# The low half of gathered rows subtracted from a copy of the high half in PSUM

### Which function is being tuned?

```
# x (6250, 512) fp32; 100000 edges src -> dst, dst ascending
def _gcn_conv(x, edge_index, W, b):          # edges and a loop at each node
    norm = dinv[src] * dinv[dst]
    out = segment_sum(norm[:, None] * (x @ W)[src], dst, num_segments=N)
    return out + b
def sage_conv(x, src, dst, Wl, Wr, b, n):
    summed = segment_sum(x[src], dst, num_segments=n)
    mean = summed / maximum(cnt, 1.0)[:, None]
    return mean @ Wl.T + x @ Wr.T + b

x = layernorm(x + _gcn_conv(x, edges, W, b) + (t_emb @ Wt + bt))     # layer 0
h = relu(sage_conv(x, src, dst, Wl1, Wr1, b1, n))                    # layer 1
x = layernorm(x + sage_conv(h, src, dst, Wl2, Wr2, b2, n))           # layer 2
```

### What does the change do?

In a split group, ScalarE writes `hi` to SBUF as before and then the rounded rows once more, 512 columns at a time, to two PSUM banks, `high_ps`. VectorE subtracts from there, in two pieces of 512 columns instead of three of 344, 336 and 344; each piece of ScalarE waits until VectorE has read that bank in the split group before. The two banks come from the products: `PR` goes from 3 to 1, `FIN_LAG` from 3 to 2, and `LEAD` from 2 to 1.

```diff
-    PIECES = ((0, 344), (344, 680), (680, CH * D))
-    PR = 3
-    LEAD = 2
-    FIN_LAG = 3
+    LEAD = 1
+    PR = 1
+    FIN_LAG = 2
...
+        high_ps = pb("high_ps", [P, CH * D], fp32)
...
+            return prod_ps[:, :]
...
+            dve.sem_inc(S["low_made"], 1)
+            dve.sem_inc(S["rows_ready"], 1)
...
-                def part(n, cols):
-
-                    rows, high, low = (of.rearrange("p c d -> p (c d)")[:, cols[0]:cols[1]]
-                                       for of in (raw[:, n, :, :], rounded(n), lo[:, n, :, :]))
-                    return v.tensor_tensor(low, rows, high.bitcast(fp32), ALU.subtract)
+                def low_part(n, j, splits):
+
+                    dve.wait_ge(S["high_shown"], splits * CH + (j + 1))
+                    return v.tensor_tensor(lo[:, n, j, :], raw[:, n, j, :], high_ps[:, j * D:(j + 1) * D],
+                                           ALU.subtract)
...
-                            dve.wait_ge(S["hi_ready"], (b - first_block) * len(split) + (hi_base + k + 1))
-                            part(n, PIECES[0])
+                            low_part(n, 0, splits).then_inc(S["low_made"], 1)
                             next(following)
-                            part(n, PIECES[1])
-                            next(following)
-                            part(n, PIECES[2]).then_inc(S["rows_ready"], 1 + unsplit_next)
+                            low_part(n, 1, splits).then_inc(S["rows_ready"], 1)
+                            last = next(following)
...
+                def show_high(n, j):
+
+                    a.activation(high_ps[:, j * D:(j + 1) * D].bitcast(f32r), raw[:, n, j, :],
+                                 ACT.Copy).then_inc(S["high_shown"], 1)
...
                             a.activation(rounded(n), raw[:, n, :, :], ACT.Copy).then_inc(S["hi_ready"], 1)
+                            splits = (b - first_block) * len(split) + (hi_base + split.index(n))
+                            act.wait_ge(S["low_made"], splits + 1)
+                            show_high(n, 0)
+                            act.wait_ge(S["rows_ready"], b * SLOTS + (NG * L + n + 1))
+                            show_high(n, 1)
...
-                        pe.wait_ge(S["rows_ready"], g + (NG * L + 1))
+                        pe.wait_ge(S["rows_ready"], g + (NG * L + 2))
```

More of the change, by code:

```diff
@@ L169, in gnn_resnorm @@
         prod_ps = pb("prod_ps", [P, PR * D], fp32)
+        high_ps = pb("high_ps", [P, CH * D], fp32)
         root_ps = pb("root_ps", [P, D], fp32)
         hist_ps = root_ps
-        tmp_ps = [prod_ps[:, n * D:(n + 1) * D] for n in range(PR)] + [sum_ps[:, 0:D]]
+        tmp_ps = [prod_ps[:, 0:D], high_ps[:, 0:D], high_ps[:, D:2 * D], sum_ps[:, 0:D]]
         names = """edges_copied pad_made dst_loaded x_loaded consts_made oh_ready oh_used hist_done deg_made
@@ L179, in gnn_resnorm @@
             mean_ready squares_made rstd_ready norm_ready x_stored h_stored h_ready x_reloaded idx_copied
-            out_stored ended_ps slot_claimed x_tail_zero""".split()
+            out_stored ended_ps slot_claimed x_tail_zero high_shown low_made""".split()
         names += """order_read order_ps order_known sort_loaded sort_consts sort_oh_made sort_ranked sort_placed
@@ L199, in product @@
         def product(t1):
-            return prod_ps[:, bass.ds((t1 % PR) * D, D)]
+            return prod_ps[:, :]
         def sums_of(L, t1, cols=D):
@@ L631, in groups @@
                         if n in split:
-                            k = split.index(n)
-                            dve.wait_ge(S["hi_ready"], (b - first_block) * len(split) + (hi_base + k + 1))
-                            part(n, PIECES[0])
+                            splits = (b - first_block) * len(split) + (hi_base + split.index(n))
+                            low_part(n, 0, splits).then_inc(S["low_made"], 1)
                             next(following)
-                            part(n, PIECES[1])
-                            next(following)
-                            part(n, PIECES[2]).then_inc(S["rows_ready"], 1 + unsplit_next)
+                            low_part(n, 1, splits).then_inc(S["rows_ready"], 1)
+                            last = next(following)
+                            if unsplit_next:
+                                last.then_inc(S["rows_ready"], 1)
                         else:
```

### Where does the old version spend its time?

One profiled execution on the slowest core, in us unless ns is written; L12 is line 12 of the kernel. 1 busy time (PEld: TensorE's weight loads), 2 busy tenths in 40 slices (PEclk: granted clock), 3 DMA queues, 4 the chain that ended last, 5 costly groups with the idle time before them and its releaser, 6 DMA issues.

```text
span 3415.2 us, 56692 instructions
## 1 busy us (share of the span) xinstructions
PE 2968.2 (87%) x9570; PEld 1635.2 (48%) x9571; DVE 2064.5 (60%) x5753; ACT 1222.8 (36%) x1724; POOL 2420.3 (71%) x2366
## 2 busy tenths in 40 slices
PE   7377889998889979999998889988999989888997
PEld 6233444444445535455544445544545554444554
DVE  8333334447777846666666666654666666666676
ACT  0411111224455533333333444442333334344444
POOL 0277777777777657777777777756777777777774
PEclk9788999999999989999999999998999999999999
DMA  4777777777777667777777777767777777777775
GB/s 169 239 205 207 210 210 220 229 236 224 227 229 234 213 206 225 219 218 220 225 226 214 233 236 237 241 211 215 217 221 214 211 214 213 211 214 212 213 212 161
DMA packets 256856, 742.10 MB, mean 217 GB/s; under 512 B 44188, under 2 KB 45758, under 8 KB 256792
## 3 DMA queue, kind: packets, MB, share of 16 engines
q0 software_dynamic: 187680, 615.14, 61.3%
q10 hardware_dynamic: 57276, 105.62, 8.7%
q1 hardware_dynamic: 11868, 20.99, 1.8%
HBM read 688.67 MB, written 53.71 MB: 217 GB/s over the span
## 4 chain that ended last, share of the span: by engine, by line
PE 52%; issue 16%; DMA 11%; POOL 7%; DVE 5%; ACT 4%; DVEq 3%; ACTq 2%; POOLq 0%; SPq 0%
PE sum_ps L920 29%; PE root_ps L927 10%; DMA raw<-table,idx_ring 9%; PE prod_ps L927 9%; POOL raw L388 7%; DVE raw L618 2%; ACT hi L784 2%; DVE oh L591 1%; PE root_ps L935 1%; PE aggT_ps L900 1%; PE selfT_ps L942 1%; PE sum_ps L888 1%; DVEq L226 1%; DVEq L591 1%; DVEq L220 1%
## 5 line engine op out<-in xcount | busy, mean ns | idle before, releaser
L388 POOL DMA_INDIRECT raw<-table,idx_ring x2346 | 2404.8, 1025 | 867.9 <-issue 688.2
L618 DVE TENSOR_TENSOR raw<-raw,hi 128x344 fp32r<-128x344 f32 (+1 forms) x2358 | 1181.8, 507 | 1013.1 <-ACT hi L784 938.1
L784 ACT ACTIVATE hi<-raw 128x1024 fp32r<-128x1024 f32 x786 | 823.8, 1057 | 1419.2 <-SPq L311 1318.1
L920 PE MATMUL sum_ps<-raw,oh 128*128 128x512 f32 x3132 | 1234.1, 516 | 1.4 <-issue 0.8
L920 PE MATMUL sum_ps<-hi,oh 128*128 128x512 f32 x1572 | 611.4, 471 | 265.3 <-DVE raw L618 236.2
L591 DVE TENSOR_SCALAR oh<-iota_row,tile_base,dst_tab 128x128 fp32r<-128x128 bf16 x2358 | 787.2, 354 | 30.8 <-DMA table<-stage 29.7
L920 PEld LDWEIGHTS sum_ps<-raw,oh 128*128 128x128 f32 x3132 | 617.3, 198 | 361.4 <-issue 265.8
L927 PE MATMUL prod_ps<-W,aggT 128*128 128x512 f32 x1176 | 538.8, 601 | 23.6 <-ACT aggT L709 23.2
L920 PEld LDWEIGHTS sum_ps<-hi,oh 128*128 128x128 f32 x1572 | 273.8, 194 | 473.7 <-issue 451.5
L927 PE MATMUL root_ps<-W,selfT 128*128 128x512 f32 x800 | 407.3, 656 | 0.0
L927 PEld LDWEIGHTS prod_ps<-W,aggT 128*128 128x128 f32 x1176 | 218.5, 191 | 278.2 <-issue 264.1
(11 more groups left out here) (129 smaller groups left out, 1334.2 us busy)
## 6 DMA issues: line engine op xcount, KB each, us to landing
selfbuf<-table ACTq DMA_DIRECT2D x152, 256.0 KB
raw<-table,idx_ring POOLq DMA_INDIRECT x2346, 3.8
table<-stage ACTq DMA_DIRECT2D x7, 1792.0 KB, 6.7
table<-X ACTq DMA_DIRECT2D x49, 256.0 KB
table<-hbuf ACTq DMA_DIRECT2D x49, 256.0 KB, 3.6
X<-table ACTq DMA_DIRECT2D x49, 256.0 KB, 4.7
X<-in_x SPq DMA_DIRECT2D x6, 2048.0 KB
out<-X ACTq DMA_DIRECT2D x48, 256.0 KB
```

The source lines that it names most:

```text
L388: nc.gpsimd.indirect_dma_start(out=raw[:, n, j, :], out_offset=None, in_=tables[L][:, :], in_offset=bass.IndirectOffsetOnAxis(ap=idx_ring[ ...
L618: return v.tensor_tensor(low, rows, high.bitcast(fp32), ALU.subtract)
L784: a.activation(rounded(n), raw[:, n, :, :], ACT.Copy).then_inc(S["hi_ready"], 1)
L920: last = mm(bank, of[:, j, :], half[:, j, :], start=fresh, stop=False, skip_group_check=True)
```

### How fast was the old version?

| | before |
|---|---|
| median of 3 runs | 3422.48 us (3420.01 to 3431.67) |
| profiled execution | 3416.99 us, span 3415.2 us |
| PE (TensorE) busy | 2968.2 us, 87% |
| POOL (GpSimd) busy | 2420.3 us, 71% |
| DVE (VectorE) busy | 2064.5 us, 60% |
| ACT (ScalarE) busy | 1222.8 us, 36% |
| granted TensorE clock | 0.947 of full speed |

### What happened to the run time?

Change in run time: +2.0%.

The kernel became slower: 3487.84 us (median of 8 runs, 3483.79 to 3496.52) against 3422.12 us (8 runs), a ratio of 1.0195 with a 95% interval of 1.0179 to 1.0211. That is 66 us, outside the range that was given.

The account below looks back on a forecast made before the run. GpSimd's gathers and their issue were taken as the pace, 3109 us of a 3415 us span. Half of the 176 us saved was counted lost, 3422 - 88 = 3334 us; predicted 3335 us, 8 in 10 between 3255 and 3440.

Parts of the forecast that it names:

- The gathers: GpSimd's 2346 gathers: from 1025 to about 950 ns once every subtraction reads one operand from PSUM, saving 176 us.
- The instructions' prices: Per group, VectorE's two subtractions 1.36 us against 1.52; ScalarE's added PSUM pieces at least 830 us in all.
- the term for what is lost: Half of GpSimd's 176 us lost to ScalarE's order and to TensorE, the pace where tiles end often.
- strongest way to the other side: 147 tile ends: TensorE waits about 1.5 us more each, 220 us; about 3470 us; slower by over 0.3% 0.19.

### Why was the prediction wrong?

**The main cause of the slowdown is the lead, one number of the change.** `LEAD` says how many groups after the end of a tile ScalarE does its part of that end. With it cut from 2 to 1 and nothing else, the kernel before took 3503.4 us against 3426.1, 77 us more (ratio 1.0236, 1.0214 to 1.0258), while the whole change cost 66 us; with the lead alone put back to 2, the changed kernel took 3450.2 us, 38 us less. ScalarE takes its engine's work in a fixed order: round group n, then do the end of a tile that closed `LEAD` groups earlier, for which it waits for TensorE's sums. By that order, with a lead of two, TensorE and VectorE have one more rounded group in hand while ScalarE stands there. With one, ScalarE comes to the wait a group sooner and can't round meanwhile. With the lead alone cut, it waited for sums at all 147 ends of a tile, 700 us in all, where it had waited 92 times, 291 us; its wait for gathered rows fell from 1318 to 969 us, and TensorE's idle time before the first products of a group rose from 265 to 327 us. Per tile end the loss is small, 77 / 147 = 0.5 us.

**The second cause is ScalarE's added work.** With the short lead, the one product bank and the earlier finish, the kernel before took 3494.7 us; with ScalarE also writing the two pieces of 512 columns to PSUM, which nobody read, it took 3528.4, 34 us more. With ScalarE's rounding to SBUF cut from 1024 to 128 columns a group, the changed kernel took 3371.9 us, 116 us less than the change. So the lead has no fixed price: 77 us in the kernel before, 38 in the changed one, and with so little rounding a lead of one was faster than the kernel before.

**The gathers: right.** The prediction said that subtractions with both operands in SBUF stretch the gathers, and that they would fall from 1025 to about 950 ns, 176 us in all. They fell to 951 ns, 173 us. With the same lead, bank and finish and with ScalarE's pieces in PSUM, but a subtraction in SBUF, they took 1022 ns. So ScalarE's writes don't do it; what is left is VectorE's subtraction, which now reads one operand from PSUM and comes in two pieces instead of three. The Trainium skill, "SBUF — State Buffer", section "Who interferes with whom", says that a VectorE instruction with two SBUF inputs contends with a GpSimd instruction that reads SBUF, and one with at most one SBUF input doesn't, outside VectorE's two-port modes. The trace agrees, if a gather, which takes its indices from `idx_ring` in SBUF, counts as such an instruction: 1022 ns with two inputs in SBUF, 951 with one.

**The instructions' prices: right.** Two subtractions were put at 1.36 us a group and took 1.364; ScalarE's pieces at 830 us or more and took 874.

**Where it failed: the term for what is lost.** The prediction counted "half of GpSimd's 176 us as lost" to ScalarE's order and to TensorE, 88 us, with no row behind the half. By its own sum, with the gathers 173 us shorter and the kernel 66 us longer, that term came to 173 + 66 = 239 us. The runs price two parts of it: 77 us for the lead alone (70 us together with the one bank and the earlier finish) and 34 us for the pieces written to PSUM on top of that. The rest, some 130 us, is by this account gather time that was saved and not passed on. The prediction's strongest way to the other side had the right place, TensorE waiting 1.5 us more at each of 147 tile ends for rows or for ScalarE, and its 3470 us lies 18 us from the measured time. But the lead alone cost 0.5 us a tile end, a third of that, so this nearness is partly luck. It stood there as the less likely case.

**Why 173 us of shorter gathers brought so little.** The prediction took GpSimd to be the pace. Its gathers and their issue did fill 2404.8 + 688.2 = 3093 us of the 3415, with 133 us of waits for slots (the prediction counted one row of two, 101 us). But the chain of work that ended last ran through TensorE for 52% of the span and through GpSimd and the transfers for 18%, so the pace was shared already. After the change GpSimd waited 400 us for free slots, 267 us more than before and more than the 173 us that the gathers gave back. From the run with the pieces written for nobody to the change, the gathers became 166 us shorter and the kernel 41 us faster; that step also has the two pieces in place of three and the waits between ScalarE and VectorE, so the 41 us are not the gathers' alone. The change with little rounding, at 953 ns a gather, was 1.6% faster than the kernel before although the lead was still one group; that the gathers made this gain is likely and not shown, since a rounding there took 303 ns instead of 1057. What they are worth at a lead of two without ScalarE's pieces, no run shows.

**The product banks didn't matter.** One bank in place of three and a finish two tiles later instead of three, alone, gave 3423.3 against 3426.1 us (0.9996, 0.9983 to 1.0009).

**What stays open.** With the lead put back to two, the change took 3450.2 us, still 26 us above the kernel before, where the prediction had 88 us below it. So the lead is not the whole of the miss. In that run ScalarE waits 168 us for VectorE to read the banks (65 us in the change) and has its 878 us of pieces to write, and TensorE waits 112 us for the transposed sums that ScalarE copies at a tile's end (23 us in the kernel before). Which of these make up the 26 us, and the saving that doesn't come, was not separated.

### What carries over to other kernels?

When a change needs room (banks, buffers) and pays for it with the distance by which one engine runs ahead of another, run that distance alone first: it is one number, and here, alone, it cost more than the whole change. Then run it in the changed kernel too, where it cost half as much. An in-order engine that waits for a later stage can't feed the earlier one meanwhile; count what the others have in hand at that moment, not the engine's busy share (ScalarE's was 35% in the run that lost 77 us). And a saving on the engine that sets the pace is worth only what is left until the next loop sets it: price that loop, by the time from its wait to the next ready group, before counting the saving.

### What was not expected of the hardware?

TensorE's mean granted clock in the profiled executions went down as the waits went up: 0.947 of full speed in the kernel before, 0.937 after, 0.939 with the lead alone, 0.945 with the rounding cut. Its 9570 products were busy for 3008.1 us after, against 2968.2. By the two clocks, 2968 x (0.947 / 0.937 - 1) = 32 us is an estimate of what the lower clock accounts for in those executions. It is not the main cause of the slowdown: among the ten runs of the kernel after, at 0.937 to 0.947, the two at 0.947 took 3485.56 and 3488.70 us, and four runs of the kernel before at that same clock took 3416.99 to 3433.04 us, so at least 52 us are there at an equal clock.
